# Turning a chunk in two halves through one PSUM bank in the dense stage of a graph network layer

## The diff under test

`ps_turn` keeps one bank of 512 columns. A chunk is turned in two halves of four transposes each; between them stands its `weigh` neighbour in TensorE's order, and the second half waits until ScalarE's Relu has read the first. ScalarE's Relu is split in the same way: the first half stands right behind Gelu, the second where the whole one stood. The other bank (`ps_const`) holds the batch-norm factors (64 columns), the row sums of the centring (16 columns) and copies of the factors for VectorE's five rows of chunks 2 to 42, so that these operands come from PSUM and no longer from SBUF. The copies are made once, ahead of the first chunk. At the start of the last stage the zeroing matmuls open the banks with `start=True`.

```diff
-        ps_turn, ps_v = ps[:, 2048:3072], ps[:, 3072:4096]
-        NW_DIS, NW_SUM, NW_VAR, NW_STD, NW_OUT = range(5)
+        ps_turn, ps_const, ps_v = ps[:, 2048:2560], ps[:, 2560:3072], ps[:, 3072:4096]
+        bn_b, x1_sums = ps_const[:, 0:D], ps_const[:, D:D + ROWS]
+        FACTORS = (COPIED - EARLY) * DVE_ROWS
+        factors_c = ps_const[:, D + ROWS:D + ROWS + 2 * FACTORS].rearrange("p (i n) -> p i n", i=2)
+        HALF = ROWS * D // 2
+
+        def factor(i, m):
+            if EARLY <= m < COPIED:
+                return factors_c[:, i, (m - EARLY) * DVE_ROWS:(m - EARLY + 1) * DVE_ROWS]
+            return norm_x[:, i, m * ROWS:m * ROWS + DVE_ROWS]
+        NW_DIS, NW_VAR, NW_STD, NW_OUT = range(4)
...
-                def relu_turned(m):
-                    act.wait_ge(turned, m + 1)
+                def relu_turned(m, half):
+                    act.wait_ge(turned, 2 * m + half + 1)
                     if m >= 2:
                         act.wait_ge(v_psum, m - 1)
-                    act.activation(rT[m % 2], ps_turn, ACT.Relu).then_inc(rT_made, 1)
+                    act.activation(rT[m % 2][:, half * HALF:(half + 1) * HALF], ps_turn, ACT.Relu).then_inc(rT_made, 1)
...
                 for j in range(len(slots) + 5):
                     each(j - 2, gelu)
+                    each(j - 3, relu_first)
                     if chunk_in(j - 4) in root_after:
                         root(chunk_in(j - 4))
                     each(j - 3, square)
                     if EARLY <= j < CHUNKS:
                         rows(j)
-                    each(j - 3, relu_turned)
+                    each(j - 3, relu_second)
...
-                def turn(m):
+                def turn(m, half):
                     pe.wait_ge(centred, m + 1)
-                    if m:
-                        pe.wait_ge(rT_made, m)
-                    for j in range(ROWS // 2):
-                        last = pe.transpose(ps_turn[:, j * P:(j + 1) * P], hd_of(m)[:, j * P:(j + 1) * P], ident[:, :])
+                    if m or half:
+                        pe.wait_ge(rT_made, 2 * m + half)
+                    for j in range(ROWS // 4):
+                        at = half * HALF + j * P
+                        last = pe.transpose(ps_turn[:, j * P:(j + 1) * P], hd_of(m)[:, at:at + P], ident[:, :])
                     last.then_inc(turned, 1)
...
                 def weigh(m):
-                    pe.wait_ge(rT_made, m + 1)
+                    pe.wait_ge(rT_made, 2 * m + 2)
...
                 for j in range(len(slots) + 5):
-                    each(j - 3, turn)
+                    each(j - 3, turn_first)
                     each(j - 5, weigh)
+                    each(j - 3, turn_second)
                     each(j - 1, z_sum)
...
-                    scale, mean2 = (norm_x[:, i, m * ROWS:m * ROWS + DVE_ROWS] for i in range(2))
+                    scale, mean2 = (factor(i, m) for i in range(2))
...
-                dve.tensor_copy(bn_b[:, :], ps_c[:, 0:D])
+                dve.tensor_copy(bn_b, ps_c[:, 0:D])
                 dve.tensor_copy(t3(b_rows, D), over_r(bn_ab[:, 1, :], 512 // D))
                 dve.drain().then_inc(vecs_copied, 1)
+                for i in range(2):
+                    dve.tensor_copy(t3(factors_c[:, i, :], DVE_ROWS),
+                                    t3(norm_x[:, i, EARLY * ROWS:COPIED * ROWS], ROWS)[:, :, 0:DVE_ROWS])
+                dve.drain()
...
                 def centre(m):
-                    dve.reduce_sum(nw_of(NW_SUM, m), t3(xd_of(m), D), AX_X)
-                    dve.drain()
-                    dve.scalar_tensor_tensor(out=t3(hd_of(m), D), in0=over_c(nw_of(NW_SUM, m), D), scalar=-1.0 / D,
+                    dve.reduce_sum(x1_sums, t3(xd_of(m), D), AX_X)
+                    dve.drain()
+                    dve.scalar_tensor_tensor(out=t3(hd_of(m), D), in0=over_c(x1_sums, D), scalar=-1.0 / D,
                                              in1=t3(xd_of(m), D), op0=ALU.mult, op1=ALU.add).then_inc(centred, 1)
...
-                    last = pe.matmul(acc[:, a * 512:(a + 1) * 512], nothing[:, 0:P], nothing, start=False, stop=True, skip_group_check=True)
+                    last = pe.matmul(acc[:, a * 512:(a + 1) * 512], nothing[:, 0:P], nothing, start=True, stop=True)
```

More of the change, by code:

```diff
@@ L55 @@
 DVE_ROWS = 5
+COPIED = 43
 S_RING = 8
@@ L150, in build @@
         b2_b = sb("b2_b", [P, D])
-        bn_b = sb("bn_b", [P, D])
         b_rows = w_ea[0:1, 0:512]
@@ L172, in build @@
         sums_tmp = sb("sums_tmp", [P, 7, ROWS])
-        nw = sb("nw", [P, 5, S_RING, ROWS])
+        nw = sb("nw", [P, 4, S_RING, ROWS])
         vecs = sb("vecs", [1, 3, D])
@@ L691, in rows @@
                     if m >= H_RING:
-                        act.wait_ge(turned, m - H_RING + 1)
+                        act.wait_ge(turned, 2 * (m - H_RING) + 2)
                     for r in range(DVE_ROWS, ROWS):
@@ L723, in square, with relu_first, relu_second @@
                     act.activation(sq_d, hd_of(m), ACT.Square).then_inc(squared, 1)
-                def relu_turned(m):
-                    act.wait_ge(turned, m + 1)
+                def relu_turned(m, half):
+                    act.wait_ge(turned, 2 * m + half + 1)
                     if m >= 2:
                         act.wait_ge(v_psum, m - 1)
-                    act.activation(rT[m % 2], ps_turn, ACT.Relu).then_inc(rT_made, 1)
+                    act.activation(rT[m % 2][:, half * HALF:(half + 1) * HALF], ps_turn, ACT.Relu).then_inc(rT_made, 1)
+                def relu_first(m):
+                    relu_turned(m, 0)
+                def relu_second(m):
+                    relu_turned(m, 1)
                 for j in range(len(slots) + 5):
                     each(j - 2, gelu)
+                    each(j - 3, relu_first)
                     if chunk_in(j - 4) in root_after:
@@ L817, in _, with turn_first, turn_second @@
                 pe.wait_ge(vecs_copied, 1)
-                def turn(m):
+                def turn(m, half):
                     pe.wait_ge(centred, m + 1)
-                    if m:
-                        pe.wait_ge(rT_made, m)
-                    for j in range(ROWS // 2):
-                        last = pe.transpose(ps_turn[:, j * P:(j + 1) * P], hd_of(m)[:, j * P:(j + 1) * P], ident[:, :])
+                    if m or half:
[3 more added lines that the diff above has]
+                        last = pe.transpose(ps_turn[:, j * P:(j + 1) * P], hd_of(m)[:, at:at + P], ident[:, :])
                     last.then_inc(turned, 1)
+                def turn_first(m):
+                    turn(m, 0)
+                def turn_second(m):
+                    turn(m, 1)
                 def z_sum(m):
@@ L1084, in dve_rows @@
                     if m >= H_RING:
-                        dve.wait_ge(turned, m - H_RING + 1)
+                        dve.wait_ge(turned, 2 * (m - H_RING) + 2)
                     part = slice(0, DVE_ROWS * D)
-                    scale, mean2 = (norm_x[:, i, m * ROWS:m * ROWS + DVE_ROWS] for i in range(2))
+                    scale, mean2 = (factor(i, m) for i in range(2))
                     h = t3(hd_of(m)[:, part], D)
@@ L1144, in add_sums @@
                     if m < LAST:
-                        dve.tensor_tensor(t3(z[m % 2], D), rows, over_r(bn_b[:, :], ROWS), ALU.mult).then_inc(agg_in_z, 1)
+                        dve.tensor_tensor(t3(z[m % 2], D), rows, over_r(bn_b, ROWS), ALU.mult).then_inc(agg_in_z, 1)
                         dve.drain().then_inc(agg_taken, 1)
                     else:
-                        dve.tensor_tensor(rows, rows, over_r(bn_b[:, :], ROWS), ALU.mult)
+                        dve.tensor_tensor(rows, rows, over_r(bn_b, ROWS), ALU.mult)
                         dve.drain()
```

## The computation

```python
# end of layer 0: "out" is the attention-weighted sum over a node's edges
out = (out - mean) * rsqrt(var + BN_EPS) * gamma + beta      # batch norm over all nodes
x = x + gelu(out + h)          # h = relu(layernorm(x)), the input of layer 0
# start of layer 1
h = relu(layernorm(x))
h = h @ W                      # then scaled by dis = rsqrt(degree + 1)
# ... msgs = h[row] * dis[row] * dis[col], summed over the edges, + b, added to x
```

## The kernel as it stood

| what | before |
|---|---|
| time, median of 3 (lowest, highest) | 2175.68 us (2162.03, 2181.32) |
| profiled execution: its own time, span | 2166.72 us, 2164.9 us |
| busy share of the span: TensorE, VectorE, ScalarE, GpSimd | 55%, 71%, 49%, 72% |
| stretch 1200 to 1300 us (dense stage): TensorE, VectorE, ScalarE, GpSimd busy | 84.72, 89.84, 85.72, 73.64 us |
| the same stretch: granted TensorE clock, share of full speed | 0.86 |
| 1024 columns on VectorE, both inputs in SBUF (`agg` x `bn_b`; centring) | 1.232; 1.229 us |
| 320 columns on VectorE, with the factors of `norm_x` in SBUF | 0.482 and 0.492 us |
| GpSimd scatters: start of the first and of the last | 1024.2, 1561.6 us |
| `v` of the last chunk but one: store issued | 1576.85 us |
| `agg` of the last chunk: load issued | 1579.28 us |

### Its profile

How to read it: one execution, slowest core, us unless ns; L and a number is a source line. 1 busy time by engine, 2 the same in 40 slices (tenths; PEclk the granted TensorE clock), 3 DMA queues, 4 the chain that set the end, 5 groups by cost and what they waited for, 6 DMA issues and landing times. The chain is left out here.

```text
span 2164.9 us, 32940 instructions
## 1 busy us (share of the span) xinstructions
PE 1186.0 (55%) x7045; PEld 875.5 (40%) x7046; DVE 1543.7 (71%) x4465; ACT 1070.4 (49%) x2783; POOL 1561.9 (72%) x1593
## 2 busy tenths in 40 slices
PE   0431724517172451716278888888855656666665
PEld 0220523405052340515144454455535555555564
DVE  6446767486776747676758898989856676777777
ACT  1442635426263542626248888888724444444431
POOL 5777777777777777777777777777737777777750
PEclk9765866759586675858568888888878899999999
DMA  6631333324133332312057888878658888887751
GB/s 96 93 99 25 110 78 97 89 56 126 30 108 78 97 89 56 101 25 70 26 170 221 247 250 250 250 237 256 206 135 187 185 195 182 186 185 173 170 118 24
DMA packets 446220, 290.92 MB, mean 134 GB/s; under 512 B 363313, under 2 KB 389489, under 8 KB 446097
## 3 DMA queue, kind: packets, MB, share of 16 engines
q1 hardware_dynamic: 387831, 237.18, 40.3%
q0 software_dynamic: 50496, 52.34, 11.4%
q10 hardware_dynamic: 7770, 0.21, 1.1%
HBM read 172.86 MB, written 116.72 MB: 134 GB/s over the span
## 5 line engine op out<-in xcount | busy, mean ns | idle before, releaser
L603 POOL DMA_INDIRECT work<-in_x,idx_stage x784 | 770.4, 983 | 250.6 <-issue 238.3
L432 POOL DMA_INDIRECT agg<-rec,row_i x392 | 409.9, 1046 | 128.7 <-issue 119.3
L1314 POOL DMA_INDIRECT rec<-vt,edge_tab x392 | 369.8, 943 | 122.7 <-issue 108.5
L1394 PE MATMUL ps<-rec,work 128*128 x2368 | 336.6, 302 | 208.4 <-issue 93.6
L1394 PEld LDWEIGHTS ps<-rec,work 128*128 128x128 f32 x2368 | 308.9, 211 | 236.8 <-issue 236.8
L644 ACT ACTIVATE work<-work,small 128x64 f32<-128x64 f32 x784 | 265.8, 426 | 112.3 <-DVE small L878 112.3
L762 PE MATMUL ps<-ident,work 128*128 128x128 f32 x392 | 78.7, 362 | 428.9 <-ACT work L644 428.8
L762 PEld LDWEIGHTS ps<-ident,work 128*128 128x128 f32 x392 | 60.8, 186 | 439.4 <-ACT work L644 439.4
L1337 ACT ACTIVATE ps<-ps,rec 128x64 f32<-128x64 f32 x784 | 168.3, 302 | 125.6 <-PE ps L1394 124.3
L1425 DVE TENSOR_TENSOR work<-ps,norm_x 128x1024 f32<-128x1024 f32 x152 | 185.6, 1221 | 51.6 <-PE ps L1394 47.1
L695 ACT ACTIVATE work<-work,norm_x 128x64 f32<-128x64 f32 x539 | 183.1, 426 | 0.7 <-DVEq L1080 0.7
(11 more groups left out here) (230 smaller groups left out, 2166.6 us busy)
## 6 DMA issues: line engine op xcount, KB each, us to landing
work<-in_x SPq DMA_DIRECT2D x98, 512.0 KB, 4.5
agg<-work SPq DMA_DIRECT2D x49, 520.0 KB
work<-agg SPq DMA_DIRECT2D x49, 520.0 KB, 5.4
x1t<-work SPq DMA_DIRECT2D x49, 512.0 KB, 6.3
vt<-work SPq DMA_DIRECT2D x49, 512.0 KB
work<-vt SPq DMA_DIRECT2D x98, 256.0 KB
work<-x1t SPq DMA_DIRECT2D x98, 256.0 KB
out_x<-work SPq DMA_DIRECT2D x97, 256.0 KB, 3.1
```

What stands on the lines that cost most here:

```text
L432: pool.indirect_dma_start(agg, bass.IndirectOffsetOnAxis(ap=row_i[:, a:a + 1].bitcast(U32), axis=0), rec[:, a, 0:ROW], None, bounds_check= ...
L603: pool.indirect_dma_start(xg[s][:, a:a + D], None, x, bass.IndirectOffsetOnAxis(ap=idx_stage[s][:, i:i + 1].bitcast(U32), axis=0), bounds_ ...
L1314: pool.indirect_dma_start(msgs[:, i * D:(i + 1) * D], None, vt, bass.IndirectOffsetOnAxis(ap=src_e[:, i:i + 1].bitcast(U32), axis=0), boun ...
L1394: last = pe.matmul(acc[:, bass.ds(to[k], 2 * D)], onehot[:, r * OH + k * P:r * OH + (k + 1) * P], over_r(msgs[:, bass.ds(of[k], D)], 2), s ...
```

## Expected

It took each chunk pair as a latency loop through the z matmuls (10.57 us), then a half bound by gapless ScalarE (9.56 us). Added costs of 5 to 8 us gave 2182 us, range 2160 to 2200.

## Timing with the edit

Run time went up by 3.7%.

| what | before | changed |
|---|---|---|
| median | 2169.26 us | 2248.24 us |
| ratio, 95% interval | 1 | 1.0373 [1.0304, 1.0442] |
| span of the profiled execution | 2164.9 us | 2247.1 us |
| stretch 1120 to 1540 us: Gelus begun | 45 | 38 |
| the same stretch: granted TensorE clock | 0.85 | 0.78 |

The account below looks back on a forecast made before the run.

Parts of the forecast that it names:

- the first Relu half runs right behind Gelu and costs only its own 0.2 us a chunk: ScalarE's Relu: two halves of 0.60 us replace one of 1.00, about 0.2 us more per chunk.
- hides what ScalarE gets more, in 4.04 us of idle time: First half of a pair, 10.57 us: ScalarE's extra work falls into its 4.04 us of waiting for z sums.
- it ends slower if weigh and the second turning half push the bias matmuls back: TensorE at lower clock: perhaps 0.8 us a pair, about 2200 us; slower by over 1% had chance 0.16.
- the second turning half, put into TensorE's gap, may raise the granted clock: Before the bias matmuls: z matmuls gain 1.8 us in half the 24 pairs, about 2155 us; over 1% faster: 0.14.
- operands from PSUM leave VectorE's times as they are: VectorE: 1024 columns take 1.22 us with one operand from PSUM, as with both in SBUF.
- shorter scatters are worth nothing: GpSimd's scatters end about 15 us before the load the last chunk waits for is issued, so less interference gains nothing.
- the sum of the costs that it did count is 5 to 8 us: Second half of pairs: 5 us Relu, up to 3 us later variance; factor copies under 1 us once.

Follow-up runs that it names:

- the split alone: The changed kernel with batch-norm factors, row sums and row factors in SBUF again, no factor copies, turning still in two halves through one bank: 2249.75 us, ratio 1.0384.

## Review

### Why the prediction was wrong

The main cause of the measured loss, 3.7% or about 80 us: the Relu of the first half was moved from late in ScalarE's step to right behind Gelu, and there it waits for the matmuls with `W` (weigh) that read the buffer it overwrites, and which run in the same step. ScalarE, which had no gap in every second step, stood still there for 2.1 us a step (37.7 us in 18 steps), and the step of a chunk grew from 9.3 to 11.1 us. TensorE, whose order of work now waits for that Relu, was granted a lower clock, 0.77 instead of 0.83 over the stage, and took 452 us instead of 404 for the same matmuls. With a third buffer for the Relu's output, and nothing else altered, the kernel took 2174.97 us against 2167.46 before: 1.0028 times, where the change took 1.0373 times; TensorE's clock and busy time came back with it (0.82 and 410 us). How much of the 80 us the lower clock makes, and how much the wait without it, no run separates.

- **That the first Relu half runs right behind Gelu and costs only its own 0.2 us a chunk.** This step failed. The prediction costed the halves (1.17 us for two against 1.00 for one, as measured) and put them into the new place as if all that they wait for were there; the wait stands in the sum at nothing. It looked at what the Relu reads, the turned half, which was ready; it passed over what the Relu writes. The wait for weigh two chunks back stands in the diff as an unchanged line. In its old place it was always met; moved 4.5 to 6 us ahead it was met in no step of the stretch that was looked at. The same wait put alone into the kernel before, ahead of the square, made it 1.0194 times as long, about 42 us.
- **That one half of a pair of chunks, the step in which ScalarE loads no table, hides what ScalarE gets more, in 4.04 us of idle time.** This failed too. That idle time ends with the z matmuls, which add `h` ahead of Gelu, and the wait reached those: TensorE does the second turning half ahead of the bias matmuls, and that half waits for the Relu half that waits for weigh. In one such step of the changed kernel the scaled `agg` was ready at 1318.48 us and the bias matmuls, which come ahead of the z matmuls, began at 1319.27. The step was 10.57 us long before and 11.11 with the change. With a bank for each turning half, and all operands in SBUF, the kernel took 1.0262 times the time before, instead of 1.0384 with one bank, so this chain is worth some 26 us, but only on top of ScalarE's wait.
- **That it ends slower if weigh and the second turning half push the bias matmuls back, to about 2200 us.** The direction of this rival was right, and a part of what it describes is in the trace: in that same step weigh took 2.95 us, at a granted clock of 0.66 from 1314.5 to 1318 us, and the bias matmuls began 0.79 us after their input. But the second turning half, 0.63 us, was as short as elsewhere; it was late because it waited for the Relu half. The rival priced TensorE's delay alone, 0.8 us a pair, and missed the circle weigh, Relu half, turning half, matmuls, with ScalarE standing still in it. The measured 2248 us lies beyond it and beyond the range.
- **That the second turning half, put into TensorE's gap, may raise the granted clock.** The opposite happened: 0.85 before, 0.78 with the change, in the stretch 1120 to 1540 us, with TensorE busy for 343.92 instead of 354.85 us. The z matmuls went from 0.85 to 0.93 us each. With the third buffer, where the turning half stands in the gap just as well, the clock was 0.84: not raised, but no longer lowered either. So the lower clock followed from the waits, and it then made weigh longer, and with it the wait: weigh took 1.95 us in one step, at a granted clock of 1.00 (2.4 GHz), and 2.95 in the next, at 0.66 on average. The Trainium skill, "TensorE: Matmul & The Clock Gate", section "A second HAM failure mode: psum-queue depth-cycling", tells of a bf16 kernel whose TensorE idles shortly but often between groups of matmuls and is moved back and forth between its two clock levels. This trace agrees in that the clock changes between groups and fell on average as the waits grew; it did change before the change as well (0.50 from 1308 to 1312.5 us, 0.99 from 1313 to 1316), and no run here held everything but the clock fixed.
- **That operands from PSUM leave VectorE's times as they are, and that shorter scatters are worth nothing.** Right for VectorE: 1024 columns took 1.22 to 1.23 us either way. The shorter scatters brought no measurable time: with the split alone, all operands in SBUF, the kernel took 1.0384 times the time before, against 1.0373 with them in PSUM. Both of these are held up by the wait; but also with the third buffer, which takes it away, the last scatter began at 1536.4 us and the last load of `agg`, which stands behind stores, was issued at 1583.5 us. No run had the operands in PSUM with the turning of before.
- **That the sum of the costs that it did count is 5 to 8 us.** The amount came out, its make-up didn't. With the third buffer, where the wait is gone, the loss was 0.28%, about 6 us, with an interval of 1 to 11 us. The step of a pair in which ScalarE loads its tables and has no gap, on which 0.2 us was laid, 5 us in all, took 9.63 us instead of 9.56, which makes 24 x 0.07 = 2 us. The rest lies in the other steps, which vary from 7.8 to 11.3 us in both kernels, so it is in part luck that the sum fits.

### What to carry to other kernels

Before an instruction is moved ahead in an engine's order, list every semaphore that it waits for, those on the buffer that it writes as well as those on its input, and look up in the timeline when each is met at the new place. A wait that has always been met is invisible in the profile of before; it becomes the longest of the stage once the instruction stands in front of its producer of the same step. A ring of two that was deep enough for the late place may need a third slot for the early one.

### What the runs showed of the hardware

The time of an indirect scatter of GpSimd depends on where VectorE's operands lie. With the batch-norm factors, row sums and row factors in SBUF a scatter took 1.05 us on average in the kernel before and 1.08 with the split alone; with them in PSUM 0.98. From 1200 to 1400 us none of 155 scatters was then over 0.973 us, while the longest of 143 before took 1.626 us (minimum, median and maximum in ns of the scatters in that stretch, before and then changed):

```profile
L432 POOL DMA_INDIRECT agg<-rec,row_i x143: 963/969/1626, 1200.0 to 1398.9; - x143
```

```profile
L432 POOL DMA_INDIRECT agg<-rec,row_i x155: 963/969/973, 1199.1 to 1399.2; - x155
```

What picks out the delayed ones is the order of starting. Two scatters of the kernel before, each beside a VectorE instruction with both inputs in SBUF (L1145 is the scaling of `agg`, L1180 the centring):

```profile
1304.13 1.23 DVE L1145 TENSOR_TENSOR ps<-work,bn_b 128x1024 f32<-128x1024 f32 x1
...
1304.88 1.31 POOL L432 DMA_INDIRECT agg<-rec,row_i  x1 [0.31 <-issue]
...
1318.35 0.97 POOL L432 DMA_INDIRECT agg<-rec,row_i  x1 [0.30 <-issue]
...
1318.50 1.23 DVE L1180 SCALAR_TENSOR_TENSOR work<-nw,work 128x1024 f32<-128x1024 f32 x1
```

The first began while the instruction ran, with 0.48 us of it left, and took 0.34 us more than 0.97. The second began 0.15 us ahead of the instruction, lay almost wholly beside it, and took 0.97 us. From 1100 to 1540 us of that kernel, 79 of 319 scatters took over 1.0 us, and all 79 had started while such an instruction was running; each took longer than 0.97 us by what was left of it, less 0.12 to 0.15 us. Of 105 scatters beside which such an instruction began only later, none took over 1.0 us.

The Trainium skill, "SBUF — State Buffer", section "SBUF: two separate sides", says that a VectorE instruction with two inputs in SBUF and a GpSimd operation that reads SBUF contend for a port pair that both share, and that the one that starts first has it for its whole length while the other is blocked. The trace agrees for the scatters that start second. It doesn't for VectorE: 44 of the centrings in that stretch began during a scatter and took 1.22 to 1.26 us, against 1.22 to 1.23 us for the others. In a kernel that is bound by such scatters, this half of the change alone could be worth more than it was here; no run here shows it.
